# Register-addressed DMAs spread between weight fills, ACT tables loaded by hand, second-matrix pieces taken in pairs, activations ahead of splits

## The edit

Four things are edited. On SyncE, the saves of `xT` go ahead of the wait of the fill beside them, the eight sorted reads of `xT` go two after each of four fills, and at a block's end the token loads go after the first fill, and the mixing-weight loads in parts of three, three and two after the second, third and fifth fill. On TensorE, the first two pieces of each group of four in a second matrix are taken together: chunks 0 to 6 of both, then chunk 7 of both. On ScalarE, tables are loaded by hand ahead of the waits; and for the second and third expert the activation of a piece goes ahead of the split of the piece three places on.

```diff
+MIX_PARTS = {1: range(0, 3), 2: range(3, 6), 4: range(6, 8)}
...
-            def load_mix(blk, zeroed):
+            def load_mix(blk, zeroed, bs=range(BB)):
 
                 sp.wait_ge(mix_zeroed, zeroed)
-                for b in range(BB):
+                for b in bs:
...
-                for m in range(NC):
-                    done = shared(k, NC + m)
-                    ffn_fill(2 * NC + m)
+                def save_x(m, done):
                     sp.wait_ge(drained[m % 2], done)
                     sp.dma_start(x_dram[:, m, :, :], xT[:, m, :].rearrange("p (b t) -> p b t", b=BB))\
                       .then_inc(x_saved, 16)
-                ffn_fill(3 * NC)
-                ffn_fill(3 * NC + 1, gate=lambda: sp.wait_ge(x_saved, saved))
-                for b in range(BB):
-                    sp.dma_start(xT[:, :, bass.ds(slot[b] * T, T)], x_dram[:, :, b, :]).then_inc(x_sorted, 16)
-                for f in range(3 * NC + 2, 4 * NC):
-                    ffn_fill(f)
+
+                for m in range(NC):
+                    done = shared(k, NC + m)
+                    ffn_fill(2 * NC + m, gate=lambda: save_x(m, done))
+                for f in range(3 * NC, 4 * NC):
+                    ffn_fill(f, gate=(lambda: sp.wait_ge(x_saved, saved)) if f == 3 * NC else None)
+                    for b in range((f - 3 * NC) * 2, min((f - 3 * NC) * 2 + 2, BB)):
+                        sp.dma_start(xT[:, :, bass.ds(slot[b] * T, T)], x_dram[:, :, b, :]).then_inc(x_sorted, 16)
...
-                    with sp.If(i < NBLK - 2):
-
-                        sp.wait_ge(act_lo, k.act + NE * NC)
-                        blk = nc.s_assert_within(i + 2, 2, NBLK - 1, skip_runtime_bounds_check_because=
-                                                 "the branch is taken only where i + 2 is a block")
-                        load_x(blk, i + 3)
                     ids = first_ids(i + 1)
+
+                    def next_mix(bs):
+
+                        with sp.If(i < NBLK - 2):
+                            blk = nc.s_assert_within(i + 2, 2, NBLK - 1, skip_runtime_bounds_check_because=
+                                                     "the branch is taken only where i + 2 is a block")
+                            load_mix(blk, i + 3, bs)
+
                     for h in range(2):
-                        fill_wo(k.pos + POS_O, range(h * RING, h * RING + 3), ids)
+                        for j in range(h * RING, h * RING + 3):
+                            fill_wo(k.pos + POS_O, (j,), ids)
+                            if j == 0:
+                                with sp.If(i < NBLK - 2):
+                                    sp.wait_ge(act_lo, k.act + NE * NC)
+                                    load_tokens(nc.s_assert_within(
+                                        i + 2, 2, NBLK - 1, skip_runtime_bounds_check_because=
+                                        "the branch is taken only where i + 2 is a block"))
+                            if 0 < j < 5:
+                                next_mix(MIX_PARTS[j])
...
+            def expert_pair(k, f, g, base, span):
+
+                at = [(k.pos + (g * RING + (k.f0 + f + s)), (f + s) % RING,
+                       k.use[s] + (g * 2 + (k.fuse[s] + (f + s) // 2))) for s in range(2)]
+                for s, (pos, slot, use) in enumerate(at):
+                    wait_piece(pos)
+                    pe.wait_ge(drained[s], use + 1)
+                    chunks(slot, GB[s], "ha", range(NC - 1), (act_hi, act_lo, base) if s == 0 else None, span)
+                for s, (pos, slot, use) in enumerate(at):
+                    chunks(slot, GB[s], "ha", [NC - 1], (act_hi, act_lo, base), span).then_inc(gemm_done, 1)
...
-                                    expert_piece(k, (x * 2 + j) * NC + s, g,
-                                                 (act_hi, act_lo, k.act + x * NC) if s == 0 and j == 1 else None,
-                                                 (first, n))
+                                    if j == 1 and s == 0:
+                                        expert_pair(k, (x * 2 + 1) * NC, g, k.act + x * NC, (first, n))
+                                    if j == 0 or s > 1:
+                                        expert_piece(k, (x * 2 + j) * NC + s, g, None, (first, n))
...
+            act.preload_act_table_set("exp_and_others")
             split_x(0)
...
                 split_ahead(0)
+                act.preload_act_table(ACT.Silu)
                 activate(0, 0, 0)
+                act.preload_act_table_set("exp_and_others")
                 act.wait_ge(r_step, k.i * R_STEPS + R_SHIFT)
                 act.activation(e_exp[:, :, :], shifted[:, :, :], ACT.Exp).then_inc(router_exp, 1)
                 split_ahead(1)
+                act.preload_act_table(ACT.Silu)
                 activate(0, 1, 0)
...
                             for s in range(RING):
+                                activate(e, e * 2 * NC + s, g)
                                 split_ahead(e * 2 * NC + s, g)
-                                activate(e, e * 2 * NC + s, g)
                                 scaled_hi(e, s, g)
+                    if e == 1:
+                        act.preload_act_table(ACT.Gelu)
+                    else:
+                        act.preload_act_table_set("exp_and_others")
```

More of the change, by code:

```diff
@@ L366, in load_mix @@
                       .then_inc(mix_landed, 16)
-            def load_x(blk, zeroed):
-                load_tokens(blk)
-                load_mix(blk, zeroed)
             sp.dma_start(idm[:, :], ids_mix).then_inc(ids_landed, 16)
@@ L416, in _ @@
             sp.wait_ge(vt_done, NC)
-            load_x(1, 2)
+            load_tokens(1)
+            load_mix(1, 2)
             fill_wo(POS_O0, range(6, NWO), ids0)
```

## What the kernel has to compute

```python
# x: (32, 64, 1024); all float32
def reference(x, ids_mix, ids_adapter, mix_w, Wq, Wk, Wv, Wo, adapter_w, gate_w, gate_b, w1, b1, w2, b2):
    x = x + attention(einsum('bct,bcd->bdt', x, mix_w[ids_mix]), Wq, Wk, Wv, Wo)   # 16 heads of 64, rotary, causal
    h = einsum('bij,bkj->bik', x, adapter_w[ids_adapter])        # one 1024x1024 adapter for each batch
    ratio = mean(abs(h[:, 19:])) / (mean(abs(h[:, :19])) + 1e-8)
    scores = softmax(concat([h, ratio]) @ gate_w + gate_b)       # 3 experts
    top_val, top_idx = top_k(scores, 2)                          # the choice of the first token serves its batch
    act = [tanh(h @ w1[0] + b1[0]), gelu(h @ w1[1] + b1[1]), silu(h @ w1[2] + b1[2])]
    out = [act[e] @ w2[e] + b2[e] for e in range(3)]
    return x + sum over the two chosen experts of top_val * out[expert]
```

## Baseline

| | |
|---|---|
| median of 3 runs | 2326.43 us (2322.74 to 2327.55) |
| profiled execution | 2326.45 us, span 2324.7 us, granted clock 0.955 |
| PE busy | 2125.5 us (91%) |
| PE weight loads | 1820.6 us (78%) |
| DVE busy | 1440.3 us (62%) |
| ACT busy | 1040.3 us (45%) |
| POOL busy | 385.4 us (17%) |
| DMA | 380.93 MB, mean 164 GB/s |

### Profiler output for the unedited kernel

One profiled execution on the slowest core, in us unless ns is written; L12 is line 12 of the kernel. 1 busy time (PEld: TensorE's weight loads), 2 busy tenths in 40 slices (PEclk: granted clock), 3 DMA queues, 4 the chain that ended last, 5 costly groups with the idle time before them and its releaser, 6 DMA issues.

```text
span 2324.7 us, 36100 instructions
## 1 busy us (share of the span) xinstructions
PE 2125.5 (91%) x11458; PEld 1820.6 (78%) x11458; DVE 1440.3 (62%) x1738; ACT 1040.3 (45%) x1373; POOL 385.4 (17%) x211
## 2 busy tenths in 40 slices
PE   9998999999897899999988999999998899679976
PEld 7776887787797788777878988778788787458876
DVE  4665778865454557886546664888654466655445
ACT  3433655544244345554414444555433245653333
POOL 3552123430000003333000001344200000000000
PEclk9998999999998979999998997999999899989988
DMA  4212655532653745653266574555246367864633
GB/s 162 73 63 105 214 190 196 192 120 83 195 166 106 250 140 193 214 198 104 82 187 187 173 240 152 191 193 188 87 125 182 108 205 242 293 210 137 199 102 109
DMA packets 227883, 380.93 MB, mean 164 GB/s; under 512 B 82149, under 2 KB 147685, under 8 KB 225637
## 3 DMA queue, kind: packets, MB, share of 16 engines
q1 hardware_dynamic: 226532, 369.99, 49.0%
q0 software_dynamic: 1152, 8.39, 1.0%
HBM read 344.77 MB, written 33.55 MB: 163 GB/s over the span
## 4 chain that ended last, share of the span: by engine, by line
PE 55%; DVE 13%; issue 11%; ACT 8%; POOL 5%; DMA 4%; SPq 2%; ACTq 0%; DVEq 0%; POOLq 0%
PE banks L622 16%; PE banks L624 16%; PE banks L623 16%; DVE w_lo_t L1238 5%; ACT w_hi_t L975 3%; POOL scratch L574 3%; DMA raw<-in_adapter_w 3%; PE banks L730 2%; PE banks L731 2%; DVE row_max L1290 1%; DVE scratch L1286 1%; PE banks L748 1%; POOL scratch L576 1%; ACT scratch L1043 1%; DVE row_sum L1294 1%
## 5 line engine op out<-in xcount | busy, mean ns | idle before, releaser
L1238 DVE TENSOR_TENSOR w_lo_t<-raw,w_hi_t 128x1024 fp32r<-128x1024 f32 x576 | 743.8, 1312 | 109.5 <-ACT w_hi_t L975 93.6
L975 ACT ACTIVATE w_hi_t<-raw 128x1024 fp32r<-128x1024 f32 x576 | 593.7, 1054 | 338.9 <-PE banks L624 238.8
L622 PE MATMUL banks<-ha_hi,w_hi_t 128*128 128x512 f32 (+1 forms) x1536 | 569.4, 371 | 21.5 <-DVE ha_lo L1238 12.2
L624 PE MATMUL banks<-ha_hi,w_lo_t 128*128 128x512 f32 (+1 forms) x1536 | 560.5, 365 | 0.0
L623 PE MATMUL banks<-ha_lo,w_hi_t 128*128 128x512 f32 (+1 forms) x1536 | 560.4, 365 | 0.0
L622 PEld LDWEIGHTS banks<-ha_hi,w_hi_t 128*128 128x128 f32 x1536 | 294.5, 192 | 72.4 <-issue 23.0
L622 PE MATMUL banks<-yy,w_hi_t 128*128 (+1 forms) x768 | 268.9, 350 | 72.8 <-issue 63.4
L624 PEld LDWEIGHTS banks<-ha_hi,w_lo_t 128*128 128x128 f32 x1536 | 294.3, 192 | 40.9
L623 PEld LDWEIGHTS banks<-ha_lo,w_hi_t 128*128 128x128 f32 x1536 | 294.5, 192 | 38.4
L623 PE MATMUL banks<-yy,w_hi_t 128*128 (+1 forms) x768 | 264.5, 344 | 0.0
L624 PE MATMUL banks<-yy,w_lo_t 128*128 (+1 forms) x768 | 263.9, 344 | 0.0
(11 more groups left out here) (140 smaller groups left out, 2729.0 us busy)
## 6 DMA issues: line engine op xcount, KB each, us to landing
raw<-in_adapter_w SPq DMA_DIRECT2D x256, 512.0 KB, 4.4
raw<-in_w SPq DMA_DIRECT2D x192, 512.0 KB, 3.3
qk_land<-in_wq SPq DMA_DIRECT2D x32, 512.0 KB, 4.9
qk_land<-in_wk SPq DMA_DIRECT2D x32, 512.0 KB, 5.7
raw<-in_wv SPq DMA_DIRECT2D x32, 512.0 KB, 4.1
raw<-in_wo SPq DMA_DIRECT2D x32, 512.0 KB, 4.7
y_dram<-yy SPq DMA_DIRECT2D x32, 512.0 KB, 6.1
yy<-y_dram SPq DMA_DIRECT2D x32, 512.0 KB, 7.1
```

Of the source, the lines that this page charges most:

```text
L622: pe.matmul(dst, l_hi, r_hi, start=start, stop=False)
L624: return pe.matmul(dst, l_lo, r_hi, start=False, stop=stop)
L975: return act.activation(dst, src, ACT.Copy)
L1238: return dve.tensor_tensor(dst, src, hi.bitcast(F32), ALU.subtract)
```

## A guess before measuring

TensorE, busy for 91% of the span, was taken as the bound, with only idle time and lowered clock to win back. 11 + 6 + 9 - 11 = 15 us won, perhaps 3 us more by clock: 2309 us, between 2292 and 2328.

## Timing with the edit

The edit saved 1.3% of the run time.

The changed kernel takes 2294.91 us (median; 2294.10 to 2297.01) against 2326.39 us of the kernel before in the same comparison: 31.5 us less, a ratio of 0.9869 with a 95% interval of 0.9852 to 0.9886. The profiled execution's span went from 2324.7 to 2295.3 us. TensorE's busy time fell by 7.9 us of these 29.4 us and its idle time by 21.5 us. It ran 11,458 matmuls before and after, so the 7.9 us are faster ones: the granted clock rose from 0.955 to 0.961 over the span.

What follows compares the result with a forecast made beforehand.

Steps and rivals of the forecast that it cites:

- the likeliest case: Whole kernel: predicted at 2309 us, with 15 us won and perhaps 3 us more from the clock.
- direction and range: Whole kernel: faster 0.74, the same 0.12, slower 0.14; between 2292 and 2328 us.
- The wait for the last chunk of an expert's activation: Step from an expert's first matrix to its second: 11 us won of TensorE's 12.2 us wait for the last chunk.
- Tables loaded early: Step from first to second matrix: 6 us won of TensorE's 9.4 us wait for an activation to free its bank.
- The clock: TensorE's lowered clock: staying up after the removed stalls, it may add 3 us won.
- The block ends: Ends of the first two blocks: 9 us won from 8.7 us of TensorE idle time and the clock.
- The cost of a pair: Second matrices: the third piece waits for the first one's bank, 0.45 us in each of 24 pairs, 11 us lost.
- The way to a slower kernel: Pairs bunch drains and splits, TensorE stands 2 us at each, 48 us in place of 11: 2348 us; slower 0.14.

## Afterwards

### Why the time fell further than the likeliest case, and what each step was worth

The kernel got 31.5 us faster (2326.4 to 2294.9 us) because TensorE stopped waiting behind two engines that work ahead of it, and its clock fell less often behind such waits. SyncE's DMAs with addresses from registers had stood ahead of weight fills; ScalarE's table loads and splits had stood ahead of activations. With the block-end loads alone put back, 13.5 us of the gain were gone; with the saves and sorted reads of `xT` put back, 7.2 us; with both of ScalarE's edits undone, 17.7 us. With the pairs undone the time did not change. Each of these differences is known to some 6 us. They add up to 38.4 us, more than the whole; which parts make each other worse was not tested by itself. The forecast was 2309 us, 17 us won; direction and range held. Of its steps, the place of the table loads was wrong, the clock was sized too low, one cause was missing and one wait was put down to the wrong edit.

**The wait for the last chunk of an expert's activation, taken as 11 us won by pairs and order.** It went from 12.2 to 0.2 us. But the pair holds only 7.1 us of it: with the pieces taken one by one again 7.3 us came back, the longest such wait 1.4 us, and the time stayed. The single wait of 5.1 us, in block 2's tanh expert, came from a fill that SyncE issued late behind eight sorted reads: with the saves and those reads put back in one piece that stage went from 28.7 to 32.3 us, although the activation no longer stood behind the split; with the split put back ahead of the activation it stayed at 28.8 us. The forecast looked for this at the split's place in ScalarE's order; it lay with the fill.

**Tables loaded early, taken as 6 us.** The wait of TensorE for the activation went from 9.4 to 1.5 us, which is near. But the forecast had the load that stands behind the wait for TensorE's first piece, and with the tables loaded automatically again, the activation still first, that load came back and TensorE did not wait for it. What it waited for was two more loads in the middle of gelu's first matrix, where ScalarE's loop turns, 1.28 us each: 2.6 us in each of three blocks, 7.9 us of the 9.4. In the kernel before, the split comes first in that loop, so one load stands ahead of the split and one ahead of the activation. With tables loaded by hand no load stands in the loop; with the activation first there is one in place of two; either edit alone keeps the stage at 24.7 to 25.5 us in blocks 1, 3 and 4, and with both undone the pair of loads, the wait and 28.1 to 30.0 us are back. That ScalarE was already behind when it came to them, by the first load and by rounds of 3.03 us against TensorE's 2.88, fits the trace but was not tested by itself. So the gain belongs to the two edits together and can't be split between them. With only the split put back ahead of the activation, the kernel lost 7.0 us, and gelu's second matrices took 6.9 us more: 2.4 us of waits for a bank and the rest clock.

The Trainium skill ("ScalarE: Activation LUTs", section "What ACT_TABLE_LOAD costs") puts a switch of tables at 1283 ns and a drain of 1380 ns. The trace agrees on the load, 1283 ns on average. It shows no drain beside it: at the turn of the loop in the kernel before a load ran from 1868.73 to 1870.01 us, the split behind it from 1870.02, the next load from 1871.10 and the activation from 1872.39, with at most 0.03 us between them, and TensorE's wait of 2.6 us is two bare loads.

**The clock, allowed 3 us.** This was too low. TensorE did the same 11,458 matmuls in 7.9 us less busy time, and inside the experts' matrices its time at 1.2 GHz went from 64.2 to 29.2 us, worth 17.5 us there; elsewhere it gave part of that back. Gelu's first matrices show both parts: of their 13.6 us, 7.9 are the wait and 5.7 the clock; in block 3 the granted clock of that stage was 0.85 before and 0.93 after. How much a wait costs in clock is not steady, though: with ScalarE's edits undone the same 2.6 us wait in block 3 went with 4.0 us at 1.2 GHz, in the kernel before with 9.0 us. So part of this term is luck of the run.

**The block ends, taken as 9 us.** Gelu's second matrices, the last of a block, fell by 12.5 us in blocks 1 and 2; with the loads alone put back these two stages lost 8.5 us and the kernel 13.5 us. The mechanism was the one named, in block 1: eight mixing-weight loads held SyncE for 10.5 us, a split waited 8.9 us for its fill, VectorE's half of the split 7.4 us behind that, and the bank that VectorE had still to drain kept TensorE 5.0 us, after which it ran at the lower clock for 3.4 us. Six of the eight loads still stand ahead of the first store, and only 0.7 us of idle time remain at that end. In block 2 the gain in this stage was 4.1 us, but a wait of 2.5 us for the first split of the output projection came right behind it; with the loads back the stage grew by only 1.5 us, so for block 2 the place of the loss is not settled.

**The cost of a pair, taken as 0.45 us in each of 24, 11 us.** This was near: TensorE waited 15.9 us for a drained bank against 0.8 us without pairs, 0.63 us a pair, and the twelve second matrices took 11.5 us less without pairs. The way to a slower kernel, 2 us at each pair, did not come; single pairs waited that long, the longest 2.9 us in block 2's tanh expert after the whole change.

**What the forecast did not have: instruction loads.** The gap ahead of the tanh expert, where TensorE branches on the span, fell from 6.4 to 3.5 us and from 7.1 to 3.2 us in blocks 1 and 3. The trace's records of the instruction queue show packets of 16,384 bytes at 628.9 and 632.0 us in block 1's gap before, and only one, at 629.9 us, after; the page counts 113 such loads before and 111 after. Without pairs they are 113 again and the gaps 6.3 and 6.2 us; in each of the five other runs with a part undone, all with pairs, they are 111. So the kernel with pairs happens to spare TensorE a load of some 3 us in two blocks: 6.8 us in all against the kernel before, and the four gaps together are 4.9 us shorter than without pairs, which pays back not quite half of what the pairs cost. Of idle time the forecast had some 15 us (11 + 6 + 8.7 - 11) and 21.5 us were won: these loads are about the size of the difference. Why this code lies better is not shown, and whether the pair is a loss of 6.6 us, as the stages say, or none, as the ratios say (0.9869 with and without), stays open within their 0.2%. The Trainium skill ("Runtime: NRT & Kernel Launch", section "Instruction fetch mechanics") says that instructions come in blocks of 16 KiB and that a taken branch to a block not at hand makes the engine wait for a DMA; the packets' size and the gaps here agree.

### What to carry to other kernels

When one queue issues both weight fills and small DMAs with addresses from registers, count how long the small ones hold the queue and put them between fills; a late fill costs not only its own split but everything that ScalarE and VectorE do behind that split, a bank's draining among it. When two edits mend the same lag, undoing either alone can show nothing at that place: undo both before calling one of them useless. Look for table loads inside a loop, and not only where the function changes: here two at the turn of a loop held TensorE, and the one at the start of the stage did not. And when code on a branching engine changes, compare the gaps at its branches and the number of instruction loads before crediting the edit with the gain.

### What the runs showed of the hardware that was not expected

TensorE stood 3 to 12 us at each branch on the span, 57.2 us of the 58.7 that it was idle ahead of first-matrix pieces after the change; one load of 16,384 bytes of instructions more or less is about 3 us of it. A table load of 1.28 us ran between two activations with no idle time around it beyond 0.03 us. And more than half of what the experts' stages won, 17.5 of 31.6 us, is TensorE's clock, not its waits.
